# Routed experts with the up weights standing: hidden features on partitions, a down product in passes of 256 columns placed last in the iteration

**Profile.** The page is one execution under the profiler, slowest core; times in us unless marked ns, Lnnn a source line. Parts: engine busy times, 40 slices in busy tenths (PEclk is TensorE's granted clock), DMA queues, the critical chain, the costliest instruction groups (busy, mean ns, idle before and its releaser), DMA issues. The chain is left out here.

```text
span 2981.9 us, 83562 instructions
## 1 busy us (share of the span) xinstructions
PE 2578.8 (86%) x28894; PEld 2027.8 (68%) x28895; DVE 1380.2 (46%) x3807; ACT 1006.5 (34%) x2181; POOL 1182.7 (40%) x1210
## 2 busy tenths in 40 slices
PE   5787782788889889888599987999999999999996
PEld 3555552677777767767477775777777777777774
DVE  3555556666657666666444444222222222222221
ACT  3666561344434444444343342221122112211221
POOL 4444342444445344444233333333333333333332
PEclk9989885889979889898799897999999999999998
DMA  2333236544545455464522332121112111211123
GB/s 48 102 99 100 93 102 126 119 96 103 113 90 111 95 114 101 98 121 88 142 85 88 99 96 69 30 33 32 33 32 33 32 33 32 33 32 33 32 33 79
DMA packets 435405, 225.99 MB, mean 76 GB/s; under 512 B 284955, under 2 KB 417520, under 8 KB 433090
## 3 DMA queue, kind: packets, MB, share of 16 engines
q1 hardware_dynamic: 399618, 180.35, 24.3%
q0 software_dynamic: 35584, 42.43, 9.2%
HBM read 138.94 MB, written 87.95 MB: 76 GB/s over the span
## 5 line engine op out<-in xcount | busy, mean ns | idle before, releaser
L2006 PE MATMUL pD<-W,hT 114*128 x1620 | 374.3, 381 | 6.3 <-DVE hT L2062 6.3
L2006 PEld LDWEIGHTS pD<-W,hT 114*128 114x128 f32 x1620 | 308.9, 191 | 68.7 <-issue 6.6
L1989 PE MATMUL pH<-W,xT 128*128 x1080 | 333.7, 451 | 1.3 <-ACT xT L2089 1.3
L1989 PE MATMUL pV<-W,xT 128*128 x1080 | 332.0, 450 | 0.0
L2094 ACT ACTIVATE sl<-pH 128x682 f32<-128x682 f32 x135 | 100.0, 741 | 616.5 <-PE pH L1989 616.5
L1436 ACT ACTIVATE Ps<-pS,nm 128x224 f32<-128x224 f32 (+7 forms) x512 | 167.1, 378 | 397.9 <-DVE nm L1281 397.9
L1989 PEld LDWEIGHTS pH<-W,xT 128*128 128x128 f32 x1080 | 205.2, 190 | 89.0 <-issue 3.4
L1159 PE MATMUL pS<-KS,Qh 64*64 64x32 f32 (+7 forms) x2048 | 216.1, 320 | 46.2 <-issue 46.1
L1989 PEld LDWEIGHTS pV<-W,xT 128*128 128x128 f32 x1080 | 194.3, 190 | 78.6
L1958 POOL DMA_INDIRECT sum_scratch<-y,sidx x135 | 215.0, 1593 | 70.5 <-issue 70.5
L2062 DVE COPY hT<-pT 114x256 f32<-114x256 f32 x135 | 57.4, 425 | 342.7 <-PE pT L1998 342.7
(11 more groups left out here) (282 smaller groups left out, 5384.0 us busy)
## 6 DMA issues: line engine op xcount, KB each, us to landing
heads_scratch<-FT SPq DMA_DIRECT2D x16, 1536.0 KB, 5.1
Fs<-heads_scratch SPq DMA_DIRECT2D x36, 512.0 KB, 5.5
W<-in_w SPq DMA_DIRECT2D x16, 684.0 KB
Fw<-heads_scratch SPq DMA_DIRECT2D x19, 512.0 KB, 5.0
xt_scratch<-NPs SPq DMA_DIRECT2D x72, 128.0 KB, 3.0
lane_M<-xt_scratch SPq DMA_DIRECT2D x18, 512.0 KB, 5.5
Qb<-heads_scratch SPq DMA_DIRECT2D x72, 128.0 KB, 4.9
Wb<-heads_scratch SPq DMA_DIRECT2D x72, 128.0 KB, 4.6
```

Source lines behind the costliest of these rows:

```text
L1989: last = mm(bank[:, i, 0:HH], xT[:, c, :], W12[:, DS(e, 1), c, m, i * HH:(i + 1) * HH].rearrange("p o n -> p (o n)"), start=(c == 0), stop ...
L2006: last = mm(pD[:, 0:D], hT[:, t, :], W3[:, DS(e, 1), t, :].rearrange("p o n -> p (o n)"), start=(t == 0), stop=(t == NHT - 1))
```

**Old kernel.**

- measured time: 2984.81 us, median of 3
- profiled execution: 2983.62 us, span 2981.9 us
- PE busy: 2578.8 us (86%)
- DVE busy: 1380.2 us (46%)
- POOL busy: 1182.7 us (40%)
- stretch 1900 to 2400 us (expert tiles): PE 500.0 us of 500, granted clock 1.00
- same stretch: DVE 138.7, ACT 101.6, POOL 184.9 us

**Task.**

```python
# T = 4096 tokens, D = 256, H = 682 hidden, E = 8 experts, K = 4 of them per token; all float32
h = embedding(x)
h = h + path_attention(layernorm(h))
u = layernorm(h)
gate = einsum('td,ed->te', u, Wg) + routing_bias
mask = one_hot(top_k(gate, 4)).sum(-2)
weights = softmax(where(mask > 0, gate, -inf)) * mask
out = swiglu(u, Ws1, Ws2, Ws3)                 # the shared expert, every token
h1, h2 = u @ W1[e].T, u @ W2[e].T              # 256 -> 682, for each expert
out = out + sum_e weights[:, e] * ((silu(h1) * h2) @ W3[e].T)   # 682 -> 256
return h + out
```

**Patch.** The up weights now stand and the tokens move: `up` does ten matmuls of 128 weight columns against 128 token columns for five full blocks of each matrix, and a rest block holds the last 42 features of both (at partitions 0 and 64). The hidden features come out on partitions, so the transposes of `g` and the copies to `hT` are gone. The down product has five parts of 128 features and one of 42. The weights of a tile's expert are copied by VectorE from `W12` to `Wh` and `Wv` in every iteration, and VectorE's loop is put in another order. The expert weights are laid out and loaded in more and smaller parts (19 DMAs per expert instead of 4) in the stage before.

```diff
@@ VectorE's loop
+            def weights_h(n, e):
+                wait(dve, n, up_r, 0)
+                dve.tensor_copy(Wh[:], W12[:, DS(e, 1), :, 0:(NW + 1) * P].rearrange("p o c n -> p (o c) n")).then_inc(w_h.sem, 1)
+
+            def weights_v(n, e):
+                wait(dve, n, up_v, 0)
+                dve.tensor_copy(Wv[:], W12[:, DS(e, 1), :, (NW + 1) * P:].rearrange("p o c n -> p (o c) n")).then_inc(w_v.sem, 1)
+
+            def rest_of(n):
+                wait(dve, n, silu_r, 1)
+                wait(dve, n, down, 0)
+                dve.tensor_tensor(gr[:], slr[64:64 + HR, :], pR[64:64 + HR, :], ALU.mult).then_inc(hidden_r.sem, 1)
+
             def hidden_of(n):
                 wait(dve, n, up_v, 1)
                 wait(dve, n, silu, 1)
-                wait(dve, n, ht_p, 0)
-                dve.tensor_tensor(g[:, 0:HF].rearrange("p (i n) -> p i n", i=2), sl[:], pV[:, :, 0:HH], ALU.mult).then_inc(hidden.sem, 1)
-
-            def features(n):
-                wait(dve, n, ht_p, 1)
                 wait(dve, n, down, 0)
-                dve.tensor_copy(hT[:, 4:NHT, :], pT[0:HT, 1, 0:(NHT - 4) * P].rearrange("p (t n) -> p t n", n=P)).then_inc(ht_v.sem, 1)
+                dve.tensor_tensor(g[:], sl[:], pV, ALU.mult).then_inc(hidden.sem, 1)
...
             with dve.Fori(0, NTILES - 1) as it:
-                features(it)
+                e_next = expert_of(it + 2)
                 tokens_in(it + 3)
+                tokens_out(it)
+                weights_h(it + 2, e_next)
+                weights_v(it + 2, e_next)
                 hidden_of(it + 1)
-                tokens_out(it)
+                rest_of(it + 1)
                 weighed(it)
@@ TensorE's loop
-            def up(n, e, m, bank, signal):
-                for i in range(2):
+            def up(W, dst, signal):
+                for j in range(NW):
                     for c in range(KC):
-                        last = mm(bank[:, i, 0:HH], xT[:, c, :], W12[:, DS(e, 1), c, m, i * HH:(i + 1) * HH].rearrange("p o n -> p (o n)"),
-                                  start=(c == 0), stop=(c == KC - 1))
+                        last = mm(dst[:, j * P:(j + 1) * P], W[:, c, j * P:(j + 1) * P], xT[:, c, :], start=(c == 0), stop=(c == KC - 1))
                 last.then_inc(signal.sem, 1)
 
-            def hidden_T(n):
+            def up_rest():
+                for c in range(KC):
+                    last = mm(pR, Wh[:, c, NW * P:(NW + 1) * P], xT[:, c, :], start=(c == 0), stop=(c == KC - 1))
+                last.then_inc(up_r.sem, 1)
+
+            def down_of(n, e):
                 wait(pe, n, hidden, 1)
...
+                for j in range(NW):
+                    mm(pD[:, 0:D], g[:, j * P:(j + 1) * P], W3[:, DS(e, 1), j, :].rearrange("p o n -> p (o n)"), start=(j == 0), stop=False)
+                last = mm(pD[:, 0:D], gr[:], W3r[:, DS(e, 1), :].rearrange("p o n -> p (o n)"), start=False, stop=True)
                 last.then_inc(down.sem, 1)
...
             def step(n, last):
...
                 wait(pe, n, xt, 1)
+                wait(pe, n, w_h, 1)
                 wait(pe, n, silu, 0)
-                up(n, e, 0, pH, up_h)
+                up(Wh, pH, up_h)
+                wait(pe, n, hidden_r, 0)
+                up_rest()
+                rows_T(n + 1)
+                wait(pe, n, w_v, 1)
+                wait(pe, n, hidden, 0)
+                up(Wv, pV, up_v)
                 if last is not None:
-                    e_last = expert_of(last)
-                    hidden_T(last)
-                rows_T(n + 1)
-                up(n, e, 1, pV, up_v)
-                if last is not None:
-                    down_of(last, e_last)
+                    down_of(last, e)
@@ ScalarE's loop
             with act.Fori(0, NTILES - 1) as it:
                 silu_of(it + 1)
-                features(it)
+                silu_rest(it + 1)
                 rows_T(it + 2)
```

More of the change, by code:

```diff
@@ L36 @@
 NLIST = NTILES + 2
+NW = HF // P
+HR = HF - NW * P
+W_LOADS = 19
 class Signal:
@@ L1491, in _, with route_and_share @@
             weights_T(0, B * NCH - 1, 1)
-def route_and_share(nc, sems, loaded, consts, h2_d, w12, w3, wg, bias, token_ids, firsts, pads, lists, W12, W3, w_in, carry, tile, expert, xn_d, acc_d, slot_d):
+def route_and_share(nc, sems, loaded, consts, h2_d, w12, w3, wg, bias, token_ids, firsts, pads, lists, W12, W3, W3r, w_in, carry, tile, expert, xn_d, acc_d, slot_d):
     with ExitStack() as ctx:
@@ L1576, in route_and_share @@
         router, chosen, place_p, placed, pairs = sig("router", 12), sig("chosen"), sig("place_p"), sig("placed", 14), sig("pairs", 3)
-        told = sig("told")
+        told, rest_zero = sig("told"), sig("rest_zero")
         scattered = Signal(nc, sems, "p4_scattered", 16 * NA * TOPK, first=0)
@@ L1600, in _ @@
             sp.dma_start(acc_d[NT * P:(NT + 1) * P, :], zeros[:]).then_inc(cleared.sem, 16)
[L1602 to L1614, removed]
+            w12_parts = w12.rearrange("p e (c m n) -> p e c m n", c=KC, m=2)
@@ new lines, in _, with load_part @@
+            w3_parts = w3.rearrange("p e (t n) -> p e t n", t=NHT)
+            pieces = []
+            for j in range(NW):
+                at = P * j
+                while at < P * (j + 1):
+                    rows = min(HT - at % HT, P * (j + 1) - at)
+                    pieces.append((j, at - P * j, at // HT, at % HT, rows))
+                    at += rows
+            def load_part(e, c):
+                for m in range(2):
+                    for to, of, units in ((m * (NW + 1) * P, 0, NW * P), (NW * P + 64 * m, NW * P, HR)):
+                        sp.dma_start(W12[:, DS(e, 1), c, to:to + units].rearrange("p o n -> p (o n)"),
+                                     w12_parts[:, DS(e + 1, 1), c, m, of:of + units].rearrange("p o n -> p (o n)")).then_inc(w_in.sem, 16)
+                for j, p0, i, r0, rows in pieces[5 * c:5 * (c + 1)]:
+                    sp.dma_start(W3[p0:p0 + rows, DS(e, 1), j, :].rearrange("p o n -> p (o n)"),
+                                 w3_parts[r0:r0 + rows, DS(e + 1, 1), i, :].rearrange("p o n -> p (o n)")).then_inc(w_in.sem, 16)
+                if c:
+                    r0 = NW * P - (NHT - 1) * HT
+                    sp.dma_start(W3r[:, DS(e, 1), :].rearrange("p o n -> p (o n)"),
+                                 w3_parts[r0:r0 + HR, DS(e + 1, 1), NHT - 1, :].rearrange("p o n -> p (o n)")).then_inc(w_in.sem, 16)
@@ new lines, in _ @@
+            sp.wait_ge(rest_zero.sem, rest_zero.count(1))
+            with sp.Fori(0, NE) as e:
+                for c in range(KC):
+                    it = e * KC + c
+                    wait(sp, it, normed, NA)
+                    sp.dma_start(rows_of(xn_d, it), xn[:]).then_inc(xn_out.sem, 16)
+                    sp.dma_start(h2s[:], rows_of(h2_d, (it + 1) % B)).then_inc(h2_in.sem, 16)
+                    load_part(e, c)
+                    wait(sp, it, summed, 1)
+                    sp.dma_start(hres[:], rows_of(h2_d, (it + 1) % B)).then_inc(res_in.sem, 16)
+                    sp.dma_start(rows_of(acc_d, it), acc[:]).then_inc(stored.sem, 16)
@@ L1634, in _ @@
                                pattern=[[1, P]], channel_multiplier=-1).then_inc(consts.sem, 1)
+            pool.memset(W12[:, :, :, NW * P:(NW + 1) * P], 0.0).then_inc(rest_zero.sem, 1)
             pool.wait_ge(cleared.sem, cleared.count(48))
@@ L1876, in route_and_share, with experts @@
     return [(moved, B), (carried, B + 1), (xt_p, B + 1), (xt, B + 1), (silu, NHT * B), (hidden, NHT * B), (up, NHT * B), (down, B)]
-def experts(nc, sems, loaded, consts, before, empty, W12, W3, w_in, tile, expert, xn_d, acc_d, slot_d, out):
-    HH = HF // 2
+def experts(nc, sems, loaded, consts, before, empty, W12, W3, W3r, w_in, tile, expert, xn_d, acc_d, slot_d, out):
     with ExitStack() as ctx:
@@ L1903, in experts @@
         xT = sb("xT5", [P, KC, P])
-        sl = sb("sl5", [P, 2, HH])
-        g = sb("g5", [P, NHT * HT])
-        hT = sb("hT5", [HT, NHT, P])
+        Wh, Wv = sb("Wh5", [P, KC, (NW + 1) * P]), sb("Wv5", [P, KC, NW * P])
+        sl = sb("sl5", [P, NW * P])
+        slr = sb("slr5", [P, P])
+        g = sb("g5", [P, NW * P])
+        gr = sb("gr5", [HR, P])
         y = sb("y5", [P, D])
-        pH = ps("pH5", [P, 2, 512])
-        pV = ps("pV5", [P, 2, 512])
-        pT = ps("pT5", [P, 2, 512])
+        pH, pV = [ps(name, [P, 2, 512])[:].rearrange("p b n -> p (b n)")[:, 0:NW * P] for name in ("pH5", "pV5")]
+        pR = ps("pR5", [P, 512])[:, 0:P]
         pX = ps("pX5", [P, 512])
@@ L1919, in experts @@
         moved, carried, xt_p, xt, silu, hidden, up_h, down = [signal.onward(rises) for signal, rises in before]
-        up_v, ht_p, ht_a, ht_v, scaled = sig("up_v"), sig("ht_p"), sig("ht_a"), sig("ht_v"), sig("scaled")
+        w_h, w_v = sig("w_h"), sig("w_v")
+        up_v, up_r, silu_r, hidden_r, scaled = sig("up_v"), sig("up_r"), sig("silu_r"), sig("hidden_r"), sig("scaled")
         done = sig("done")
```

(82 more changed lines are left out.)

**Effect.** Run time went up by 5.6%.

The changed kernel takes 3145.8 us (median of 4, 3138.64 to 3157.38) beside 2978.93 us for the kernel before: a ratio of 1.056, 95% interval 1.0516 to 1.0604. It is slower. The prediction was 3240 us, range 3140 to 3380.

A forecast was written before the change was run, and what follows sets the result against it. The prediction took VectorE's new order, waiting on the add, to bound the kernel: 5.4 + 0.8 + 2.1 + 0.8 + 0.3 + 0.5 = 9.9 us, 1.85 over 8.05, +250 us over 134 turns, loads 5 at most; 3240 us, range 3140 to 3380.

The forecast's parts named there:

- That TensorE bounds the kernel before, and VectorE's order the kernel after: Expert stage: TensorE never idles before, at 8.05 us per iteration; afterwards VectorE's new order decides, at 9.9 us.
- The size of the ring: Expert stage, from one y through its add and VectorE's work to the next y: 9.9 us, 1.85 more than 8.05.
- The add: Expert stage, from the end of y to the landing of its add into device memory: 5.4 us.
- the products with y: VectorE's loop, after the weight copies: g 0.8 us, the rest 0.3 and y 0.5.
- The weight copies: VectorE's copies of 1536 and 1280 elements: 2.4 us at the memset's rate, perhaps 1.6, taken as 2.1.
- The register load and addresses: VectorE's loop, after the add has landed: register load and two address copies, estimated 0.8 us.
- Three smaller sums of the prediction: Whole-kernel times: 2915 us if TensorE rules, near 3180 with copies of 1.6 us, near 3370 with 3.0 us.
- The cost of loading the weights in 19 parts per expert: Stage before the expert stage: the many small weight loads hide behind the shared expert, 5 us at most.
- TensorE's own new iteration: Expert stage: TensorE would need about 7.5 us per iteration after the change.
- the rival case of 2915 us: Expert stage: VectorE does not wait for the add's landing, copies hide, TensorE's 7.5 us rule; chance of faster 0.04.
- the four terms of the forecast: TensorE's iteration: H with the rest 2.4 us, row transposes 0.3, V 2.2, down product 2.6.
- The other figure that the prediction gave for TensorE: TensorE's iteration about 9.0 us if short instructions come 0.145 us apart, as the transposes were taken to do.

**Why the prediction was right, and where its terms were off.**

**The main cause.** The kernel became slower because VectorE's new order put both weight copies and the products of the next tile into one ring with GpSimd's add. The scaled result y of a tile must be added into device memory before VectorE may read the next tile's addresses; that add takes 5.4 us, from the end of y until it has landed and GpSimd goes on. In the kernel before, VectorE still idled 1.21 us ahead of y for the down product, so that ring was shorter than TensorE's iteration of 8.06 us. Now it is add 5.4, addresses 0.6, weight copies 1.6, g, the rest and y 1.65: 9.24 us per tile. 133 turns of 1.17 us more are 155.5 of the 160.9 us between the two profiled executions; the rest lies at the start and the end of the stage. It is shown by moving the addresses and y behind the weight copies but ahead of the products, with all the copies kept: 2996.99 us instead of 3145.8, no difference from the kernel before that its interval resolves (ratio 1.0011, 0.9982 to 1.004).

**That TensorE bounds the kernel before, and VectorE's order the kernel after: right.** TensorE was busy 500 of 500 us before and 443.81 after. Three more interventions moved the time as a ring must: the two address copies alone moved behind the weight copies and products gave 3031.99 us; copies of 8 columns per half of the weights instead of 768 and 640, in the change's own order (which leaves out the change of expert), gave an iteration of 8.156 us and 2996.74 us in all; and copying the second weights twice, on an engine that idles 4 us of each iteration, raised it by 0.80 to 10.026 us.

**The size of the ring: 9.9 us forecast, 9.23 measured.** The add (5.4) and the products with y (1.6 forecast, 1.65 measured) held. The weight copies were mis-sized: 2.1 us taken, from a memset at 0.85 ns per element and a guess that copies might run faster, and 1.61 us measured by starts (0.87 and 0.74). The longest copies known before were of 512 elements out of PSUM at 692 ns; out of SBUF 1536 elements take 960 ns, about half per element. The Trainium skill, "VectorE: DVE Perf Modes", section "The perf-mode tier table" and its part "Why PSUM operands drop a tier", states that rate: a float32 copy within SBUF goes at twice the base rate, one with PSUM at the base rate. The trace agrees: from 1280 to 1536 elements within SBUF the copy grows by 0.14 us (0.55 ns per element), from 256 to 512 out of PSUM by 0.267 us (1.04 ns).

The register load and addresses were put at 0.8 us and took 0.57, because part of them was counted twice. The register load comes behind the landing, as the chain of the kernel after shows, but its time lies mostly inside the 5.4, which runs to GpSimd's next instruction (2512.43) and not to the end of the DMA (2511.81):

```profile
2508.03 3.78 DMA sum_scratch<-y,sidx
2511.97 0.31 DVEq L2067
2512.32 0.19 DVEq L2067
```

The two terms, less the 0.05 us of the products, are 0.67 us per turn, some 90 us in all, against 94 between 3240 and 3145.8. Both were sized too long, so they added up instead of cancelling: the measured time lies only 6 us above the lower end of the range, and that it lies inside is in part luck. Three smaller sums of the prediction are a few microseconds off what its own terms give: 2918 where it has 2915, and 3171 and 3358 where it has 3180 and 3370.

**The cost of loading the weights in 19 parts per expert: at most 5 us forecast, not resolved.** The expert stage of the changed kernel started at 1864.22 us and that of the kernel before at 1861.18, 3.0 us apart. But in the seven profiled kernels that have the new loading, with the same code up to that point, this start lies anywhere from 1845.15 to 1884.07 us. So nothing here contradicts the forecast, and nothing shows it. What the prediction left out is the new start of the stage itself, where TensorE waits for the first copies: 7.8 us more up to the first y.

**TensorE's own new iteration: wrong, 7.5 us forecast, 8.11 measured.** This did not set the time, but it made the rival case of 2915 us far too bright: with the ring out of the way the kernel took 2996.99 us. By starts in the kernel with y ahead of the products, the four terms of the forecast came out so: H with the rest 2.78 us instead of 2.4, the row transposes 0.22 instead of 0.3, V 2.24 instead of 2.2, and the down product 2.88 instead of 2.6. The first has two faults: the rest block is four instructions (two chunks, twice each) where the sum had counted two, and an instruction of 128 columns costs 0.117 us in pH and 0.112 in pV instead of 0.108. The fourth comes from the down product's part of 42 rows, ahead of and behind which the weight loads stop for 0.33 us. Taking a full part of 128 rows in its place (which leaves the last 42 features out of the result) gave 7.735 us per tile and 2938.67 us, ratio 0.9869 to the kernel before; pH then fell to 2.23 us too. Taking the part's weights from a fixed address changed nothing (8.113 us per tile).

The other figure that the prediction gave for TensorE, 9.0 us with instructions 0.145 us apart "as the transposes do", rests on a misreading. The 0.87 us from pT to pV holds the row transposes too:

```profile
2404.55 0.38 PE L1983 MATMUL pX<-ident,xs 128*128 128x128 f32 x2
```

So the six transposes of g took 0.65 us, 0.108 apart. For the same reason the change saves 0.65 us of transposes and not 0.87: against the old iteration that is -0.65 for the transposes, +0.44 for the rest block, -0.01 for the up products and +0.29 for the down product, 0.07 us more (8.113 against 8.058 on the mean). The transposes' gain was spent on the odd 42 features. A rest that keeps the function and avoids the 42-row shape was not tried.

**What to carry to other kernels.**

Before new work goes into a loop of an in-order engine, find the waits in that loop that end on a slow round trip, here the wait for an accumulating DMA of 5.4 us, and sum everything between that wait and the instruction that starts the next round trip; an engine that idles 4 us per iteration has no free time behind such a wait. Put what closes the round trip (here the scaled result) first once its input is there, and the rest after it. When a dimension does not divide by 128, price the remainder block, as here, by its instructions and by the stops around it, not by its share of the arithmetic. And before a few microseconds are read out of the start of a late stage, look at how much that start moves between executions of the same code: here by 39 us.

**What the runs showed of the hardware.**

- The weight loads of TensorE ran ahead without a stop between parts of 128 rows, but stopped for 0.33 us ahead of a part of 42 rows and for 0.33 us behind it, with the address in a register and without. The cost with the slower start of pH was 0.38 us per iteration (8.113 to 7.735 us). Parts of 114 rows did not do this: in the kernel before, the twelve instructions of the down product come 0.216 us apart and pH of 128 rows follows at the same distance (2407.07 to 2409.66 us). Why the part of 42 rows stops the loads stays open.
- VectorE's weight copies slow GpSimd down where they meet its issues. In the changed kernel, where the gather's issue runs beside the full copies, it took 1701 ns (mean of 88), with copies of 16 elements in the same order 996 ns (mean of 99), and with the full copies kept but y ahead of the products, where they do not meet it, also 996 ns (mean of 100). With the addresses behind the products the add's issue grew from 1.59 to 2.71 us where it met the copy of Wh. The Trainium skill, "GPSIMD Engine Reference", section "Key points", says that GpSimd shares its SBUF interfaces with VectorE and contends with its instructions in a 2-port perf mode or with two SBUF inputs; the trace agrees. The groups of GpSimd in the kernel after and with short copies:

```profile
L1982 POOL DMA_INDIRECT xs<-xn_scratch,gidx x88 | 149.6, 1701 | 44.8 <-issue 44.8
```

```profile
L1982 POOL DMA_INDIRECT xs<-xn_scratch,gidx x99 | 98.6, 996 | 51.3 <-issue 51.3
```
